# A gather table of corner differences for bilinear sampling, and a new split of the interpolation between VectorE and ScalarE

## The edit

The table row holds the upper left corner, the lower minus the upper left, and the same two for the difference of right and left column. Each tile of 128 positions is transposed four times, once per corner, VectorE subtracts in SBUF, and one DMA writes whole rows of two tiles. Border cells come from the zero margin of y, so the validity masks and the four weight products go; only the two fractions are kept. For two thirds in three VectorE interpolates along x (192 columns) and y (96 columns); for the other third ScalarE multiplies the x differences and VectorE adds.

```diff
-SHIFT = (0, 1, ST57, ST57 + 1)
+SHIFT = (0, ST57, 1, ST57 + 1)
+CT = 2
-NG = -(-GT // 4)
+NG = -(-GT // CT)
-    put("corners", NG, 29, 0.7)
+    put("corners", GT, 29, 2.4)
-    put("rows_and_weights", 6, 68)
+    put("rows_and_weights", 4, 69)
...
-                                for a in range(4):
-                                    row = LEAD + 4 * P * j - SHIFT[a]
-                                    sp.dma_start(corner_d[at.par][row:row + nt * P, a * C:(a + 1) * C].rearrange("(t p) c -> p t c", p=P),
-                                                 cort[:, k, 0:nt, :]).then_inc(s_cor[k], 16)
+                                row = CT * P * g
+                                sp.dma_start(corner_d[at.par][row:row + nt * P, :].rearrange("(t p) c -> p t c", p=P),
+                                             cort[:, k, 0:nt, :, :].rearrange("p t a c -> p t (a c)")).then_inc(s_cor[k], 16)
...
-                    for a in range(min(4, GT - 4 * j)):
-                        q = (4 * j + a) * P
+                    for a in range(4):
+                        q = j * P + SHIFT[a]
                         mm = pe.transpose(bank[:, a * C:(a + 1) * C], aux[0:C, q:q + P], ident[0:C, 0:C])
...
-            def weigh_first(sa, n):
+            def weigh(sa, n):
...
                 for a in range(THIRD):
-                    for c in range(2):
-                        g = gbuf[:, k, 4 * a + c, :]
-                        ins = act.activation(g, g, ACT.Copy, scale=wts[:, sa.par, t, THIRD * th + a, c:c + 1])
-                ins.then_inc(s_first, 1)
+                    step = gbuf[:, k, 4 * a + 2:4 * a + 4, :].rearrange("p a c -> p (a c)")
+                    ins = act.activation(step, step, ACT.Copy, scale=wts[:, sa.par, t, THIRD * th + a, 0:1])
+                ins.then_inc(s_part, 1)
...
-                        if tick < N_TH:
-                            weigh_first(sa, tick)
+                        if tick < N_TH and tick % 3 == SHARED:
+                            weigh(sa, tick)
...
+                elif name == "corners" and (j % CT == CT - 1 or j == GT - 1):
...
+                    right, left = (cell[:, :, a:a + 2, :].rearrange("p t a c -> p t (a c)") for a in (2, 0))
+                    dve.tensor_tensor(right, right, left, ALU.subtract).then_inc(s_dif, 1)
+
+                    wait(dve, s_dif, at.at(2 * NG, 2 * g + 1))
+                    dve.tensor_tensor(cell[:, :, 1::2, :], cell[:, :, 1::2, :], cell[:, :, 0::2, :], ALU.subtract).then_inc(s_dif, 1)
...
-                    link(dve.tensor_scalar(m0, fl, 0.0, None, ALU.is_ge))
...
-                    for a, my in enumerate((m0, m1)):
-                        for b, mx in enumerate((m0, m1)):
-                            link(dve.tensor_tensor(wts[:, at.par, :, :, 2 * a + b].rearrange("p t u -> p (t u)"), pair(my, 1), pair(mx, 0),
-                                                   ALU.mult), wait_for=False)
+                    link(dve.tensor_tensor(wts[:, at.par, :, :, :].rearrange("p t u c -> p (t u c)"), off, fl, ALU.subtract),
+                         wait_for=False)
...
-            def weigh(sa, n, c):
+            def lerp(sa, n, axis):
...
+                if axis == 0 and th == SHARED:
+
+                    wait(dve, s_part, sa.at(N_SHARED, t + 1))
+                    cell = gbuf[:, k, :, :].rearrange("p (t a) c -> p t (a c)", a=4)
+                    dve.tensor_tensor(cell[:, :, 0:2 * C], cell[:, :, 0:2 * C], cell[:, :, 2 * C:4 * C], ALU.add).then_inc(s_mid, 1)
+                    return
+                if axis == 0:
                     wait(dve, s_got[k], (sa.use(N_TH, n, RING) + 1) * (16 * THIRD))
...
                 for a in range(THIRD):
-                    total = gbuf[:, k, 4 * a, :]
-                    ins = dve.scalar_tensor_tensor(out=total, in0=gbuf[:, k, 4 * a + c, :],
-                                                   scalar=wts[:, sa.par, t, THIRD * th + a, c:c + 1],
-                                                   in1=total, op0=ALU.mult, op1=ALU.add)
-                ins.then_inc(s_mid if c < 3 else s_mul, 1)
+                    to, step = (gbuf[:, k, 4 * a + x:4 * a + x + 2 - axis, :].rearrange("p a c -> p (a c)") for x in (0, 2 - axis))
+                    ins = dve.scalar_tensor_tensor(out=to, in0=step, scalar=wts[:, sa.par, t, THIRD * th + a, axis:axis + 1],
+                                                   in1=to, op0=ALU.mult, op1=ALU.add)
+                ins.then_inc(s_mul if axis else s_mid, 1)
...
-                    for c in range(1, 4):
+                    for axis in range(2):
                         if sa is not None and 0 <= tick - LAG_DVE < N_TH:
-                            weigh(sa, tick - LAG_DVE, c)
-                        if c <= len(steps):
-                            depthwise(ex, steps[c - 1])
-                    for n in steps[3:]:
+                            lerp(sa, tick - LAG_DVE, axis)
+                        if axis < len(steps):
+                            depthwise(ex, steps[axis])
+                    for n in steps[2:]:
                         depthwise(ex, n)
```

More of the change, by code:

```diff
@@ L36 @@
 FLAT = NT * P
-SHIFT = (0, 1, ST57, ST57 + 1)
-LEAD = SHIFT[3]
-GT = -(-(58 * ST57) // P)
+SHIFT = (0, ST57, 1, ST57 + 1)
+GT = -(-(58 * ST57 + 1) // P)
 AUXW = GT * P
-NG = -(-GT // 4)
-GRID = LEAD + GT * P
+CT = 2
+NG = -(-GT // CT)
+GRID = AUXW
 KW = W // 2 + 1
@@ L57 @@
 FFT_USES = 2 * 7 + 2 * 8
-N_F = 2 * FFT_USES + NG + N_CV
-RW_STEPS = (0, 6, 11, 15, 21, 23, 25)
+N_F = 2 * FFT_USES + GT + N_CV
+RW_STEPS = (0, 6, 9, 11, 13)
 N_IDX = RW_STEPS[-1]
-N_ROWS = RW_STEPS[4]
+N_ROWS = RW_STEPS[2]
 ZCH = 4 * P
@@ L128 @@
 LAG_DVE, LAG_PE = 1, 3
+SHARED = 2
+N_SHARED = NT
 LAG_TAPS, LAG_MIX, LAG_TURN = 6, 7, 8
@@ L182, in expand_schedule @@
     for t, name, _ in ATTEND:
-        other[t + DVE_LAG] += {"rows_and_weights": 3.0, "scale": 1.5, "cols0": 0.25, "cols1": 0.25, "pooled": 3.0}.get(name, 0)
+        other[t + DVE_LAG] += {"rows_and_weights": 2.5, "corners": 0.4, "scale": 1.5, "cols0": 0.25, "cols1": 0.25, "pooled": 3.0}.get(name, 0)
     weight = [0.9 if u == KT - 1 else 1.7 for u in range(KT) for _ in range(TAPS1)]
@@ L278, in build @@
         w2o = sb("w2o", [C, 2, CH * W])
-        aux = sb("aux", [AUXC, AUXW])
+        aux = sb("aux", [AUXC, AUXW + SHIFT[3]])
         abuf = sb("abuf", [P, FQ1 * H])
@@ L283, in build @@
         mag = sb("mag", [P, NFREQ])
-        cort = sb("cort", [P, YR, 4, C])
+        cort = sb("cort", [P, YR, CT, 4, C])
         ybase = sb("ybase", [P, 2, NT, C])
@@ L289, in build @@
         zc = sb("zc", [C, 2, ZCH])
-        wts = sb("wts", [P, 2, NT, TAPS, 4])
+        wts = sb("wts", [P, 2, NT, TAPS, 2])
         rowi = sb("rowi", [P, 2, NT * TAPS], I32)
@@ L379, in build @@
         s_pick = sem("s_pick")
-        s_edges = sem("s_edges")
         s_coord = sem("s_coord")
@@ L408, in build @@
         s_fqd = sem("s_fqd")
+        s_dif = sem("s_dif")
         s_cor = [sem(f"s_cor{k}") for k in range(YR)]
@@ L416, in build @@
         s_vturn = sem("s_vturn")
-        s_first = sem("s_first")
+        s_part = sem("s_part")
         s_mid = sem("s_mid")
@@ L466, in _ @@
             sp.wait_ge(s_zeroed, 1)
[L467 to L472, removed]
+            sp.dma_start(aux[C:AUXC, 0:AUXW], d["planes"]).then_inc(s_coord, 16)
             sp.wait_ge(s_x, 16)
@@ L504, in iteration @@
                                 sp.dma_start(auxg[C + 4:C + 5, 1:57, 1:57], freq_d[None, :, :]).then_inc(s_fq, 16)
[L505 to L509, removed]
+                            if name == "corners" and (j % CT == CT - 1 or j == GT - 1):
+                                g = j // CT
+                                k = at.slot(NG, g, YR)
+                                nt = j + 1 - CT * g
+                                wait(sp, s_dif, at.at(2 * NG, 2 * g + 2))
+                                if g == 0:
                                     sp.sem_inc(s_sturn, 1)
                                     wait(sp, s_mul, at.at(N_TH, -N_TH))
-                                for a in range(4):
-                                    row = LEAD + 4 * P * j - SHIFT[a]
-                                    sp.dma_start(corner_d[at.par][row:row + nt * P, a * C:(a + 1) * C].rearrange("(t p) c -> p t c", p=P),
-                                                 cort[:, k, 0:nt, :]).then_inc(s_cor[k], 16)
+                                row = CT * P * g
+                                sp.dma_start(corner_d[at.par][row:row + nt * P, :].rearrange("(t p) c -> p t c", p=P),
+                                             cort[:, k, 0:nt, :, :].rearrange("p t a c -> p t (a c)")).then_inc(s_cor[k], 16)
                     if tick == START - 1 and old is not None:
@@ L558, in iteration @@
                     last = max(t for t in range(NG) if sa.slot(NG, t, YR) == k)
-                    wait(pool, s_cor[k], (sa.use(NG, last, YR) + 1) * 64)
+                    wait(pool, s_cor[k], (sa.use(NG, last, YR) + 1) * 16)
```

(64 more changed lines are left out.)

## The computation

```python
x0 = jnp.floor(px); y0 = jnp.floor(py)
wx1 = px - x0;      wy1 = py - y0
v00, m00 = gather(x0, y0)           # value, and 1 inside the image, 0 outside
v10, m10 = gather(x0 + 1, y0)
v01, m01 = gather(x0, y0 + 1)
v11, m11 = gather(x0 + 1, y0 + 1)
out = (v00 * ((1 - wx1) * (1 - wy1) * m00) + v10 * (wx1 * (1 - wy1) * m10)
       + v01 * ((1 - wx1) * wy1 * m01) + v11 * (wx1 * wy1 * m11))
...
y_def = jnp.einsum('bcthw,oct->bohw', sampled, def_w)
z = (1 - gate) * y_base + gate * y_def      # then normalised over the batch, + x, relu
```

## The kernel as it stood

| | before |
|---|---|
| device time, median of 3 | 13427.64 us (13412.06 to 13434.53) |
| the profiled execution: its own time; span | 13412.06 us (the lowest of the three times); 13412.5 us |
| TensorE matmuls, busy | 11070.7 us, 83% |
| VectorE | 10308.5 us, 77% |
| GpSimd | 9139.8 us, 68% |
| ScalarE | 8556.2 us, 64% |
| chain that ended last | PE 45%, ACT 13%, DVE 12%, issue 12%, POOL 8%, DMA 8% |

### Its profile

One profiled execution on the slowest core, in us unless ns is written; L12 is line 12 of the kernel. 1 busy time (PEld: TensorE's weight loads), 2 busy tenths in 40 slices (PEclk: granted clock), 3 DMA queues, 4 the chain that ended last, 5 costly groups with the idle time before them and its releaser, 6 DMA issues.

```text
span 13412.5 us, 235909 instructions
## 1 busy us (share of the span) xinstructions
PE 11070.7 (83%) x70022; PEld 9280.4 (69%) x70022; DVE 10308.5 (77%) x23154; ACT 8556.2 (64%) x23657; POOL 9139.8 (68%) x7204
## 2 busy tenths in 40 slices
PE   4888888888888888888888888888888888888840
PEld 2777777777777677777777777777777777777730
DVE  6688777888778878877878877787877878887642
ACT  3566666666666666666666666666666666666642
POOL 0377777777777777777777777777777777777650
PEclk6778877778777777787777887777878778787755
DMA  0244544444544444454444454444445444444569
GB/s 20 76 141 139 148 132 135 130 124 137 146 134 137 135 118 137 140 148 130 139 128 127 137 147 136 133 141 115 140 137 149 133 136 137 119 137 140 157 174 293
DMA packets 953063, 1832.19 MB, mean 137 GB/s; under 512 B 568111, under 2 KB 571935, under 8 KB 936358
## 3 DMA queue, kind: packets, MB, share of 16 engines
q0 software_dynamic: 460800, 1416.04, 36.8%
q1 hardware_dynamic: 490924, 400.06, 10.6%
HBM read 1534.82 MB, written 280.73 MB: 135 GB/s over the span
## 4 chain that ended last, share of the span: by engine, by line
PE 45%; ACT 13%; DVE 12%; issue 12%; POOL 8%; DMA 8%; SPq 0%; ACTq 0%; DVEq 0%; POOLq 0%
PE bank L803 9%; POOL gbuf L571 8%; PE bank L783 8%; ACT gbuf L1017 6%; DMA gbuf<-corner_scratch,rowi 6%; DVE dwo L1146 5%; PE bank L619 5%; PE bank L712 4%; PE bank L795 4%; PE bank L608 3%; PE bank L652 2%; PE bank L687 2%; PE bank L671 2%; DMA xb<-x_scratch 2%; DVE gbuf L1286 2%
## 5 line engine op out<-in xcount | busy, mean ns | idle before, releaser
L571 POOL DMA_INDIRECT gbuf<-corner_scratch,rowi x7200 | 9139.6, 1269 | 3854.4 <-issue 2033.6
L1017 ACT ACTIVATE gbuf<-gbuf,wts 128x96 f32<-128x96 f32 x14400 | 4070.3, 365 | 1231.5 <-DMA gbuf<-corner_scratch,rowi 1213.6
L1146 DVE SCALAR_TENSOR_TENSOR dwo<-hbuf,wdw,dwo 128x1568 f32<-128x1568 f32 x2048 | 3773.8, 1845 | 114.0 <-issue 63.1
L1286 DVE SCALAR_TENSOR_TENSOR gbuf<-gbuf,wts 128x96 f32<-128x96 f32 x14400 | 3721.8, 313 | 102.6
L803 PE MATMUL bank<-wd,samp 97*128 97x96 f32 x14400 | 2335.0, 333 | 486.7 <-ACT zc L1037 485.2
L803 PEld LDWEIGHTS bank<-wd,samp 97*128 97x128 f32 x14400 | 2251.1, 247 | 598.8 <-ACT samp L1026 595.2
L1280 DVE TENSOR_TENSOR gbuf<-gbuf 128x288 f32<-128x288 f32 x2400 | 1093.6, 456 | 1759.8 <-ACT gbuf L1017 1734.2
L783 PE MATMUL bank<-wc,aux 102*128 102x164 f32 x14400 | 2294.9, 318 | 7.7 <-DMA aux<-freq_scratch 7.6
L783 PEld LDWEIGHTS bank<-wc,aux 102*128 102x128 f32 x14400 | 2207.1, 203 | 79.3 <-issue 4.7
L608 PE MATMUL bank<-xb,w1t 96*128 96x392 f32 (+1 forms) x2240 | 1288.5, 673 | 409.0 <-ACT hbuf L866 389.8
L795 PE MATMUL bank<-ident,gbuf 128*96 128x128 f32 x7200 | 1481.6, 324 | 44.0 <-ACT samp L1026 35.2
(11 more groups left out here) (161 smaller groups left out, 10264.1 us busy)
## 6 DMA issues: line engine op xcount, KB each, us to landing
corner_scratch<-cort SPq DMA_DIRECT2D x768, 192.0 KB
gbuf<-corner_scratch,rowi POOLq DMA_INDIRECT x7200
gbuf<-z_scratch SPq DMA_DIRECT2D x32, 1200.0 KB, 12.7
xb<-in_x SPq DMA_DIRECT2D x32, 1176.0 KB, 8.7
x_scratch<-xb SPq DMA_DIRECT2D x32, 1176.0 KB, 5.8
xb<-x_scratch SPq DMA_DIRECT2D x32, 1176.0 KB, 16.6
out<-dwo SPq DMA_DIRECT2D x32, 1176.0 KB, 8.2
z_scratch<-zc SPq DMA_DIRECT2D x192, 192.0 KB
```

The lines of the kernel that those rows point to most:

```text
L571: pool.indirect_dma_start(out=gbuf[:, k, 4 * a:4 * a + 4, :].rearrange("p a c -> p (a c)"), out_offset=None, in_=corner_d[sa.par], in_offs ...
L1017: ins = act.activation(g, g, ACT.Copy, scale=wts[:, sa.par, t, THIRD * th + a, c:c + 1])
L1146: dve.scalar_tensor_tensor(out=dst, in0=hb[:, dy:dy + rows, dx:dx + W], scalar=wdw[:, k, tap + 1:tap + 2], in1=dst, op0=ALU.mult, op1=ALU. ...
L1286: ins = dve.scalar_tensor_tensor(out=total, in0=gbuf[:, k, 4 * a + c, :], scalar=wts[:, sa.par, t, THIRD * th + a, c:c + 1], in1=total, op ...
```

## Timing with the edit

The kernel now needs 3.0% more time.

The changed kernel takes 13816.83 us (median of four runs, 13805.51 to 13837.92) against 13423.1 us before: 1.0298 times the time, 95% interval 1.0281 to 1.0314. It is 394 us slower.

What follows compares the result with a forecast made beforehand. GpSimd's own pace, 354 us per image, plus 42 us held up, mainly at image boundaries. 7 plus 4 minus 2 gives 9 to 10 us per image, about 310 us over 32 images and ramps: 13,110 us, between 12,780 and 13,440.

Steps and rivals of the forecast that it cites:

- GpSimd sets the pace: Steady state: GpSimd, issuing the gathers, runs at its own pace for 354 us of 395 us per image.
- the hold-up: GpSimd is held up for 42 us per image, the long part where one image ends and the next begins.
- The boundary gets shorter: Where two images meet, VectorE loses small weight operations (7 us per image) and interpolates more cheaply (3 to 4 us more).
- Some twelve small operations less: VectorE's stretch at the image boundary: weight operations of about 0.57 us each go, 7 us per image.
- a cheaper interpolation: VectorE at the image boundary: thirds cost 2.2 or about 1.7 us against 2.33 before; some 12 thirds give 3 to 4 us.
- The change leaves the number and size of the gathers alone: GpSimd's gathers, 225 to an image, stay the same in number and size; the sum has no term for them.
- The table costs 2 us per image: Table stretch: 78 more TensorE transposes, below 21 and nearer 13 us, mostly in spare time; 2 us per image charged beyond it.
- The strongest way to a slower kernel: Table stretch bound by TensorE, some 13 us on top; boundary gains only 8 us: 13,590 us; slower by over 0.2%: 0.15.

Runs made afterwards that it cites:

- both edits: Changed kernel with VectorE's two interpolation steps back to back ahead of the depthwise products and five slots instead of two for the table's groups: 13324.03 us, 0.9918 times before.

## Looking back

### Why the prediction was wrong

The forecast was 13,110 us, 2% faster; measured were 13816.83 us, 3% slower. The main cause is that the new interpolation, with a depthwise product of VectorE between its two steps, made GpSimd's gathers longer, from 290.0 to 311.9 us per image, in a kernel whose pace is GpSimd's. The second cause is the ring of two slots in which the new table is put together: with five slots the kernel took 302 us less.

- **GpSimd sets the pace: right.** The prediction read 354 us of work and 42 us of hold-up per image and looked for the gain in the hold-up alone. In both traces the time between two gathers is at its floor of 0.307 us in nearly all of the image.
- **The boundary gets shorter: right, by less than forecast.** Some twelve small operations less and a cheaper interpolation were to bring 10 to 11 us per image where two images meet. With the new sampling over the old table the time between gathers fell by 15.6 us per image, but only 8.2 us of it there; most of the rest came at the first five of an image's 75 thirds, of three gathers each (3.3 us), and at thirds 25 to 30 (3.2 us), which the forecast did not name.
- **"The change leaves the number and size of the gathers alone": the step that failed.** It is true of number and size, and was taken for the duration: the sum has no term for longer gathers. A gather's time was treated as GpSimd's own, but the median gather of before took 966 ns and the mean 1291: nearly all of that difference lies in gathers that end at a fixed distance, 0.13 or 0.82 us, after an instruction of VectorE with two operands in SBUF. The change put one depthwise product between two dependent steps of the interpolation and so removed pauses, short stops of VectorE in which held gathers came free: 119 instead of 178 per image. With only the order put right, both steps first and then the products, the gathers fell from 311.9 to 293.8 us per image and the time by 324 us to 13493 us, without one instruction less on any engine. The new sampling over the old table had the long gathers (311.8 us) and the new table under the old sampling didn't (291.1 us).
- **The table costs 2 us per image, by TensorE's transposes beyond the spare time: wrong in size and in the engine.** The forecast took the 78 added transposes for nearer 13 us, most of it in spare time; the row it read, 22.6 us busy for 156, gives 11 us. The new table alone lengthened the waits by 10.4 us per image and the time by 344 us to 13782 us. With a quarter of the table's transposes the changed kernel took 13805 us, 12 us less; with the table's subtractions cut to two columns 52 us less. With five slots instead of two it took 13515 us, ScalarE's wait for the table's DMA, 5 us per image, was gone, and the time between gathers fell by 8.4 us per image. The groups went from seven to thirteen, each now passes through ScalarE, VectorE twice and the DMA queue before its slot is free, and the ring stayed at two. The copies that samples need stand behind that wait in ScalarE's order, so it reaches GpSimd as waiting for the transposes of samples, which fell from 205.6 to 158.8 us in 2,420 us with five slots.
- **The strongest way to a slower kernel** was put into the table's stretch, by TensorE, at 13,590 us. The place was right for one of the two causes, the mechanism wasn't, and the larger cause wasn't named at all.

The sum per image: 21.9 us of longer gathers, less 15.6 us of shorter waits by the sampling, plus 7.3 us of waits by the table (97.8 less 90.5 us) is 13.6 us; 32 times that is 435 us, and 394 us were measured; the first and the last images, which these means over images 4 to 28 leave out, were not taken apart. With both causes removed, order and slots, the kernel took 13324 us and was 0.8% faster than before, 214 us short of the forecast. How much of this gain is the change's own is not shown: the kernel before was run neither with another order of VectorE's list nor with a longer ring.

That the order of VectorE's list sets the length of the gathers is shown by the run that changed the order alone. That it does so by the pauses fits every run (with 175 pauses per image or more the gathers take 290 to 297 us, with 126 or fewer 311 to 312 us), but no run added or took away a pause by itself, and 24 of the 77 long gathers per image of the changed kernel end without one. That it is the two operands in SBUF which hold a gather is read from the trace only, from the two distances, which are kept also when an instruction with a single SBUF operand follows without a pause. No run took the second operand away. The Trainium skill, SBUF — State Buffer, section "Who interferes with whom", states that "a DVE instruction with two SBUF inputs contends with a GpSimd instruction that reads SBUF". The same page of the Trainium skill, SBUF — State Buffer, section "SBUF: two separate sides", states that the one which starts first has the shared port pair for the whole instruction. The trace agrees for the gathers, which read their row numbers from SBUF, and goes further: a gather of 3.84 us got no turn between seven instructions in a row. The section "Who interferes with whom" of the Trainium skill also infers why tensor_tensor did not stall a DMA: it takes only the read interface, and the making of descriptors needs the write interface. Whether a gather here is held while it reads row numbers or while it makes descriptors, no run separates.

### What to carry to other kernels

Where GpSimd's gathers set the pace, their mean duration can be a result of what VectorE does beside them, as it was here: compare mean and median first (1291 and 966 ns), and before moving work to VectorE or reordering its list look for the pauses in which held gathers come free. When a buffer is filled in more and smaller groups, or passes through more engines before it is free, count the ring's slots anew; the wait shows on the engine that works in order, and is paid by whoever stands behind it. A share of the chain tells where the last path ran, not what would shorten it: TensorE's share rose from 45% to 54%, and taking back as many of the table's transposes as the change had added, 78 per image, was worth 12 of 394 us.

### What the runs showed of the hardware

- A gather of 128 rows of 1,536 bytes takes 0.95 us of GpSimd with VectorE idle, and up to 7.98 us in the changed kernel between 5700 and 8120 us, where VectorE goes on without a break (3.92 us at most in the same stretch of the run with both steps ahead of the products).
- In a row of depthwise products of 1568 columns (1845 ns), each of which waits some 35 ns for the one before it, one gather comes through per product: ten in 20 us. Two such products without that pause held one gather for 3.92 us.
- The mean granted clock of TensorE between thirds 35 and 40, where the table is built, was 0.69 in the changed kernel and 0.94 with five slots. It does not go with the wait for the table alone: it was 0.77 before, 0.87 with the new table under the old sampling (11.8 us between these gathers) and 0.83 with both edits (5.4 us).
